# First attention layer of a four-layer graph network: input rows loaded two batches ahead, key projection moved up, first scores of the next batch issued one step sooner

### What does this kernel compute?

```python
h = jnp.maximum(_layernorm(x, axis=-1), 0.0)
q, k, v = proj(Wq, bq), proj(Wk, bk), proj(Wv, bv)      # [B, 4, 512, 32]
attn = jnp.einsum('bhnd,bhmd->bhnm', q, k) * D ** (-0.5)
attn = jnp.where(adj[:, None, :, :] == 0, NEG, attn)
attn = jax.nn.softmax(attn, axis=-1)
out = jnp.einsum('bhnm,bhmd->bhnd', attn, v)            # heads side by side again
out = out @ Wo.T + bo
x = x + layernorm(out) * gamma + beta
```

### What does the change do?

SyncE issues the load of the rows of batch b0+2 at the head of a step, where it issued those of b0, and at the start those of batches 0 and 1; there are four semaphores for them in place of two. TensorE turns the rows of b0 at the end of a step (before: those of b1 in the first round of the next), and ScalarE's ReLU of them follows in the last round. The query projection follows the first score product of round 1, the key projection the last of them. The first four score products of b1 stand in the last round, between the turned probabilities of b2, where they stood at the head of the next step. VectorE and ScalarE do their pieces in the matching order. Nothing of the arithmetic changes.

```diff
         def _(sp):
+            def load_x(b):
+                sp.dma_start(x_rows(X, b)..., dram["x"][b.n:b.n + 1, :, :]...).then_inc(x_got[b.n % 4], 16)
...
-                if b0:
-                    sp.dma_start(x_rows(X, b0)..., dram["x"][b0.n:b0.n + 1, :, :]...).then_inc(x_got[b0.par], 16)
-                    if b0.n == 0:
-                        sp.dma_start(rows[:], dram["rows"]).then_inc(rows_got, 16)
+                if b0 and b0.n == 0:
+                    load_x(Batch(0))
+                    load_x(Batch(1))
+                    sp.dma_start(rows[:], dram["rows"]).then_inc(rows_got, 16)
+                if b0 and b0.n + 2 < BATCH:
+                    load_x(Batch(b0.n + 2))
...
         # VectorE
+                masked_scores(b2, 0, 0)
                 if b0:
-                    dve.wait_ge(x_got[b0.par], 16 * (b0.pair + 1))
+                    dve.wait_ge(x_got[b0.n % 4], 16 * (b0.n // 4 + 1))
                     norm.moments_of(nc, dve, x_tiles(X, b0), b0)
-                masked_scores(b2, 0, 0)
                 masked_scores(b2, 0, 1)
...
+                masked_scores(b2, 3, 3)
+                evacuate(b2, 3, 1)
                 if b3:
                     dve.wait_ge(s["y_ready"], b3.n + 1)
                     post.moments_of(nc, dve, lambda t: y[:, t * DIM:(t + 1) * DIM], b3)
-                masked_scores(b2, 3, 3)
-                evacuate(b2, 3, 1)
-                if b3:
                     post.aggregates(nc, dve, b3)
...
         # ScalarE
                 exponentials(b2, 0, 0)
-                if b1:
-                    rectify(b1)
                 evacuate(b3, 3, 3)
+                if b1:
+                    high_half(b1, "q", qhi, w["bqs"][:, 0:1])
                 exponentials(b2, 0, 1)
...
                 evacuate(b2, 0, 3)
+                if b1:
+                    high_half(b1, "k", khi, w["bk"][:, 0:1])
...
                 exponentials(b2, 3, 2)
+                if b0:
+                    rectify(b0)
                 exponentials(b2, 3, 3)
...
         # TensorE
-                for hd in range(HEADS):
-                    scores(b2, 0, hd)
                 transpose_probs(b3, 3, 3)
-                if b1:
-                    rows_to_columns(b1)
                 scores(b2, 1, 0)
+                if b1:
+                    pe.wait_ge(s["hT_ready"], b1.n + 1)
+                    nc.tensor.matmul(psW[:], w["wqT"][:], hT[:], start=True, stop=True).then_inc(s["q_psum"], 1)
                 transpose_probs(b2, 0, 0)
...
                 scores(b2, 1, 3)
+                if b1:
+                    pe.wait_ge(s["qlo_ready"], b1.n + 1)
+                    nc.tensor.matmul(psW[:], w["wkT"], hT[:], start=True, stop=True).then_inc(s["k_psum"], 1)
...
                 transpose_probs(b2, 2, 3)
+                scores(b1, 0, 0)
                 if b3:
                     pe.wait_ge(s["oT_ready"], b3.n + 1)
...
                 transpose_probs(b2, 3, 0)
+                scores(b1, 0, 1)
                 transpose_probs(b2, 3, 1)
+                scores(b1, 0, 2)
                 weigh(b2, 0, (2, 3))
+                if b0:
+                    rows_to_columns(b0)
                 transpose_probs(b2, 3, 2)
+                scores(b1, 0, 3)
```

More of the change, by code:

```diff
@@ L194, in layer0 @@
         rows_got = k.sem("rows_got")
-        x_got = [k.sem(f"x_got{i}") for i in range(2)]
+        x_got = [k.sem(f"x_got{i}") for i in range(4)]
         adj_got = [k.sem(f"adj_got{i}") for i in range(2)]
@@ L205, in _ @@
         def _(sp):
+            def load_x(b):
+                sp.dma_start(x_rows(X, b).rearrange("p (t c) -> p t c", c=DIM),
+                             dram["x"][b.n:b.n + 1, :, :].rearrange("b (t p) c -> p (b t) c", p=P)
+                             ).then_inc(x_got[b.n % 4], 16)
             def step(found):
                 b0, b1 = found[0], found[1]
-                if b0:
-                    sp.dma_start(x_rows(X, b0).rearrange("p (t c) -> p t c", c=DIM),
-                                 dram["x"][b0.n:b0.n + 1, :, :].rearrange("b (t p) c -> p (b t) c", p=P)
-                                 ).then_inc(x_got[b0.par], 16)
-                    if b0.n == 0:
-                        sp.dma_start(rows[:], dram["rows"]).then_inc(rows_got, 16)
+                if b0 and b0.n == 0:
[4 more added lines that the diff above has]
+                    load_x(Batch(b0.n + 2))
                 if not b1:
@@ L335, in step @@
                 b0, b1, b2, b3 = found
+                masked_scores(b2, 0, 0)
                 if b0:
-                    dve.wait_ge(x_got[b0.par], 16 * (b0.pair + 1))
+                    dve.wait_ge(x_got[b0.n % 4], 16 * (b0.n // 4 + 1))
                     norm.moments_of(nc, dve, x_tiles(X, b0), b0)
-                masked_scores(b2, 0, 0)
                 masked_scores(b2, 0, 1)
+                if b3:
+                    reciprocals(b3)
+                masked_scores(b2, 0, 2)
+                if b1:
+                    low_half(b1, "q", qhi, qlo, w["bqs"][:, 0:1])
+                masked_scores(b2, 0, 3)
+                evacuate(b2, 0, 1)
                 if b0:
                     norm.aggregates(nc, dve, b0)
-                masked_scores(b2, 0, 2)
-                if b3:
-                    reciprocals(b3)
-                masked_scores(b2, 0, 3)
-                evacuate(b2, 0, 1)
                 masked_scores(b2, 1, 0)
+                masked_scores(b2, 1, 1)
                 if b1:
-                    low_half(b1, "q", qhi, qlo, w["bqs"][:, 0:1])
-                masked_scores(b2, 1, 1)
+                    low_half(b1, "k", khi, klo, w["bk"][:, 0:1])
                 masked_scores(b2, 1, 2)
-                if b3:
-                    divided(b3)
+                if b1:
+                    mask(b1)
                 masked_scores(b2, 1, 3)
@@ L359, in step @@
                 masked_scores(b2, 2, 0)
-                if b1:
-                    low_half(b1, "k", khi, klo, w["bk"][:, 0:1])
                 masked_scores(b2, 2, 1)
-                if b1:
-                    mask(b1)
+                if b3:
+                    divided(b3)
                 masked_scores(b2, 2, 2)
@@ L416, in rectify @@
                 act.wait_ge(s["hT_psum"], b.n + 1)
-                if b.n >= 1:
-                    act.wait_ge(s["v_psum"], b.n)
                 nc.scalar.activation(hT[:], psW[:], ACT.Relu).then_inc(s["hT_ready"], 1)
@@ L430, in step @@
                 exponentials(b2, 0, 0)
+                evacuate(b3, 3, 3)
                 if b1:
-                    rectify(b1)
-                evacuate(b3, 3, 3)
+                    high_half(b1, "q", qhi, w["bqs"][:, 0:1])
                 exponentials(b2, 0, 1)
@@ L437, in step @@
                 exponentials(b2, 0, 3)
-                if b1:
-                    high_half(b1, "q", qhi, w["bqs"][:, 0:1])
                 evacuate(b2, 0, 2)
@@ L443, in step @@
                 evacuate(b2, 0, 3)
+                if b1:
+                    high_half(b1, "k", khi, w["bk"][:, 0:1])
                 exponentials(b2, 1, 1)
                 evacuate(b2, 1, 0)
-                if b3:
-                    shares(b3)
                 exponentials(b2, 1, 2)
@@ L451, in step @@
                 evacuate(b2, 1, 2)
-                if b1:
-                    high_half(b1, "k", khi, w["bk"][:, 0:1])
+                if b3:
+                    shares(b3)
                 exponentials(b2, 2, 0)
@@ L531, in turn_shares @@
                 if b1:
-                    pe.wait_ge(s["qlo_ready"], b1.n + 1)
+                    pe.wait_ge(s["klo_ready"], b1.n + 1)
                 else:
@@ L543, in step @@
                 b0, b1, b2, b3 = found
-                for hd in range(HEADS):
-                    scores(b2, 0, hd)
                 transpose_probs(b3, 3, 3)
+                scores(b2, 1, 0)
                 if b1:
-                    rows_to_columns(b1)
-                scores(b2, 1, 0)
+                    pe.wait_ge(s["hT_ready"], b1.n + 1)
+                    nc.tensor.matmul(psW[:], w["wqT"][:], hT[:], start=True, stop=True).then_inc(s["q_psum"], 1)
                 transpose_probs(b2, 0, 0)
@@ L554, in step @@
                 scores(b2, 1, 2)
-                if b1:
-                    pe.wait_ge(s["hT_ready"], b1.n + 1)
-                    nc.tensor.matmul(psW[:], w["wqT"][:], hT[:], start=True, stop=True).then_inc(s["q_psum"], 1)
                 transpose_probs(b2, 0, 2)
                 scores(b2, 1, 3)
+                if b1:
+                    pe.wait_ge(s["qlo_ready"], b1.n + 1)
+                    nc.tensor.matmul(psW[:], w["wkT"], hT[:], start=True, stop=True).then_inc(s["k_psum"], 1)
                 transpose_probs(b2, 0, 3)
@@ L565, in step @@
                 scores(b2, 2, 1)
-                if b3:
-                    turn_shares(b3, b1)
                 transpose_probs(b2, 1, 1)
@@ L570, in step @@
                 transpose_probs(b2, 1, 2)
+                if b3:
```

(6 more changed lines are left out.)

### What did one profiled run look like?

The page is one execution under the profiler, slowest core; times in us unless marked ns, Lnnn a source line. Parts: engine busy times, 40 slices in busy tenths (PEclk is TensorE's granted clock), DMA queues, the critical chain, the costliest instruction groups (busy, mean ns, idle before and its releaser), DMA issues. The chain is left out here.

```text
span 1147.8 us, 20981 instructions
## 1 busy us (share of the span) xinstructions
PE 899.4 (78%) x6118; PEld 683.2 (60%) x6148; DVE 825.2 (72%) x2476; ACT 764.8 (67%) x1683; POOL 582.9 (51%) x884
## 2 busy tenths in 40 slices
PE   2688888888888898278777748898989898667775
PEld 1455555555555565257666736677777677556665
DVE  2456767767676676478888337989898987679993
ACT  1577777777777787187777446766565654288884
POOL 3114444454444423656555368676767674235543
PEclk9989999999999999689999869999999999889999
DMA  6434444334454430333322022121212120001011
GB/s 145 97 86 91 90 87 91 84 83 85 91 111 89 88 74 11 55 56 56 56 40 37 1 37 38 19 38 19 38 19 38 20 38 1 1 11 37 29 39 37
DMA packets 61504, 62.02 MB, mean 54 GB/s; under 512 B 7632, under 2 KB 48592, under 8 KB 61264
## 3 DMA queue, kind: packets, MB, share of 16 engines
q0 software_dynamic: 25344, 25.17, 15.2%
q1 hardware_dynamic: 36048, 35.52, 12.0%
HBM read 56.46 MB, written 4.19 MB: 53 GB/s over the span
## 5 line engine op out<-in xcount | busy, mean ns | idle before, releaser
L403 ACT ACTIVATE att_prob<-att_score,att_low 128x512 f32<-128x512 f32 x256 | 184.1, 720 | 90.4 <-DVE att_low L282 90.3
L496 PE MATMUL att_psT<-all_kept,att_prob 128*128 128x128 f32 x1024 | 166.0, 286 | 39.3 <-ACT att_prob L403 39.1
L496 PEld LDWEIGHTS att_psT<-all_kept,att_prob 128*128 128x128 f32 x1024 | 117.5, 143 | 109.6 <-ACT att_prob L403 84.7
L282 DVE CUSTOM_DVE_ANT_0 att_score<-att_psS,att_away 128x512 f32<-128x512 f32 x256 | 168.8, 676 | 0.6 <-issue 0.6
L1061 DVE COPY_PREDICATED kinds_chosen<-kinds_is_kind,kinds_psS 128x256 f32<-128x256 uint16 x384 | 134.8, 438 | 40.7 <-PE kinds_psS L1186 39.4
L481 PE MATMUL att_psS<-att_ks,att_qs 96*128 96x512 f32 x256 | 115.6, 482 | 33.6 <-DVE att_low L282 12.2
L1184 PE MATMUL kinds_psS<-kinds_hhi,kinds_ahi 128*128 128x512 f32 x256 | 116.9, 457 | 2.3 <-DVE kinds_not_first L1093 0.9
L412 ACT ACTIVATE att_probT<-att_psT 128x512 f32<-128x512 f32 x192 | 112.5, 586 | 3.4 <-PE att_psT L496 1.5
L104 POOL TENSOR_SCALAR att_post_var<-att_post_mv 128x4 f32<-128x4 f32 x16 | 3.1, 193 | 199.1 <-DVE att_post_mv L93 199.1
L1186 PE MATMUL kinds_psS<-kinds_hhi,kinds_alo 128*128 128x512 f32 x256 | 101.3, 396 | 0.0
L1185 PE MATMUL kinds_psS<-kinds_hlo,kinds_ahi 128*128 128x512 f32 x256 | 100.7, 393 | 0.0
(11 more groups left out here) (134 smaller groups left out, 2184.8 us busy)
## 6 DMA issues: line engine op xcount, KB each, us to landing
att_adj<-in_adj POOLq DMA_DIRECT2D x16, 512.0 KB, 6.5
att_qs<-att_qhi SPq DMA_DIRECT2D x128, 64.0 KB, 3.3
att_ks<-att_khi SPq DMA_DIRECT2D x128, 64.0 KB, 2.0
gat_adj<-in_adj POOLq DMA_DIRECT2D x16, 512.0 KB, 5.6
kinds_adj<-in_adj POOLq DMA_DIRECT2D x16, 512.0 KB, 5.6
all_x<-in_x SPq DMA_DIRECT2D x16, 256.0 KB, 3.0
att_qs<-att_qlo SPq DMA_DIRECT2D x64, 64.0 KB, 2.4
att_ks<-att_klo SPq DMA_DIRECT2D x64, 64.0 KB, 2.0
```

What stands on the lines that cost most here:

```text
L282: nc.vector.tensor_tensor_reduce(score[:, hd, :], psS[:, hd, :], away[:, b.par, nt * NODES:(nt + 1) * NODES], 1.0, FAR, ALU.add, ALU.min, ...
L403: nc.scalar.activation(prob[:, g % 2, hd, :], score[:, hd, :], ACT.Exp, bias=low[:, g % 2, hd:hd + 1], scale=-1.0, accum_out=total[:, b.pa ...
L496: last = nc.tensor.transpose(psT[:, hd % 2, mt, :], prob[:, g % 2, hd, mt * P:(mt + 1) * P], c["ident"])
```

### How fast was the old version?

| | |
|---|---|
| median of three runs | 1144.14 us |
| profiled execution, its own time | 1149.65 us |
| its span in the trace | 1147.8 us |
| mean granted TensorE clock | 0.955 of full |
| busy over the span: PE, VectorE, ScalarE, GpSimd | 78%, 72%, 67%, 51% |
| busy from 256 to 284 us (28 us of the first layer): PE, VectorE, ScalarE, GpSimd | 24.15, 18.85, 21.01, 12.56 us |
| VectorE waits for the input rows (`all_x`), 60 to 460 us | 26.0 us, 13 times |
| TensorE's output projection (L601), one batch | 1.06 us |
| one score product (L481) at 281.55 us | 0.48 us |

### What was expected?

The first layer's step was taken as bound by the loop of stacking copies and TensorE's work behind them: 13 steps add 16 us, start gains 4, end loses 3; 1144 + 15, about 1158 us, range 1122 to 1180.

### Did it help?

New time over old: 1.0132, so slower.

The changed kernel takes 1162.33 us (median of four, 1154.86 to 1162.41) where the kernel before took 1144.08 us (median of four): ratio 1.0132, 95% interval 1.0068 to 1.0197. Run again later beside the other experiments it took 1156.32 us against 1148.29 us, ratio 1.0084 (1.0052 to 1.0116). The ratios are estimated over all executions and are not the quotients of the two medians. The changed kernel is slower by about one per cent, 8 to 18 us by the medians.

A forecast was written before the change was run, and what follows sets the result against it.

The forecast's parts named there:

- The bound: First layer: the step is closed by 24 q/k stacking copies on SyncE's queue, 17.25 us, plus 8.37 us to the next.
- the removed wait for input rows: VectorE's wait at the step's start, 1.43 us, is taken away, but the 17.25 us of copies stay.
- the new tail: TensorE's work from first score product to next query halves: at least 9.3 us where 8.4 were.
- the 0.3 us allowed: Added to the step because the ReLU now stands ahead of the last exponential, whose turning precedes the query product.
- The ends: First step gains about 4 us by turning early; the last drain gives about 3 back.
- The way named to the other side: Copies land before TensorE's wait as query halves start earlier; 13 steps end near 1115 us; faster by over 1%: 0.27.

### Why was the prediction right in the end, and where its steps were not?

The forecast was 1158 us, range 1122 to 1180 (its own terms, 16 of steps less 4 at the start and plus 3 at the end, on 1144, give 1159). Measured were 1162.33 us, and 1156.32 us the second time. The main cause of the slowdown is the place of the first four score products of the next batch. In the changed kernel they stand inside the last round, in TensorE's in-order stream, and the first of them waits for all 24 copies that stack queries and keys. With these four alone put back at the head of the next step, the rest of the change kept, the kernel took 1102.88 us where the kernel before took 1147.55. With these four alone moved in the kernel before, it took 1204.07 us. So the rest of the change is worth about 45 us, and the early scores cost more than that.

- **The bound was right.** The forecast said that the step is closed by a loop, 24 copies on one queue (about 17 us) and then TensorE's work up to the next query halves, and not by an engine's sum. With 16 copies in place of 24 from the third batch on and the order untouched, the changed kernel fell to 1111.61 us and its step from 25.76 to 23.76 us.
- **That the removed wait for input rows would not pay out was right.** It had taken 26.0 us of VectorE over 13 steps and is gone. It lay inside the loop, where TensorE waited 12.2 us over 13 steps behind it. But the loop took in the early scores and the rest of the last round in its place: one full-clock step took 25.76 us after, 25.62 before.
- **The length of the new tail was mis-sized.** The forecast added up busy times from the first score product to the next copies and came to at least 9.3 us, with a wait 9.6, and so to a step 1.2 us longer, +16 us over 13 steps. Measured are 8.73 us, 8.37 before. Busy times of consecutive products overlap: from a turning (busy 0.60 us) to the score product behind it only 0.35 us pass. The waits between them were larger than the 0.3 us allowed, 0.28 for a masked score and 0.71 for the last exponential. In the two profiled executions the twelve steps in the middle of the layer together became only 1.96 us longer (321.98 against 320.02 us), drops of the clock included, where the forecast had 14.
- **The ends.** Predicted were 4 us gained at the start and 3 lost at the end. The third batch's copies start 5.61 us earlier (67.63 against 73.24), and from the copies of the last batch but one to the last output sum it takes 79.19 us in place of 70.44, 8.75 more. With the 1.96 us of the middle that is 5.1 us, the whole difference of the two profiled executions (1154.86 and 1149.65 us). In a second trace of the changed kernel the end is 8.04 us longer, in the one with TensorE's wait filled (below), which has no drop there, 6.19. Why the rest of it is longer was not tested.
- **A term was missing: TensorE's clock.** The forecast took a step at the full clock and said nothing of drops. In the changed kernel TensorE idles about 2 us a step at the copies and its granted clock is then found at 1.2 GHz in the tail that everything waits for; 9 of 14 steps had a drop, 6 before. With two products that nobody reads put into that wait, no drop was left in the first layer and the kernel took 1146.04 us, 10.3 under the changed kernel beside it and level with the kernel before (ratio 0.9979, 0.9950 to 1.0007). The other traces agree: none of 14 steps had a drop with the scores back at the head, all 14 with the early scores alone, where TensorE waits 4.35 us. The page "TensorE: Matmul & The Clock Gate" of the Trainium skill, section "HAM oscillation — how this bites in real kernels", describes a matmul loop in which the wait for DMA between pieces of work brings the clock down each time. The trace agrees as to the place, with 0.50 granted right behind 2.3 us that had 0.46 us of work, but here it happens in 9 steps of 14 and not in each.

So +15 us was forecast from 16 us of longer steps, and 8 to 18 us came with another make-up: the middle steps hardly longer, an end that lost more and a start that gained more than reckoned, and a clock that no term named. That the size came out is luck. The 10.3 us are what all drops of the changed kernel cost as the filled wait shows it, not the difference to the kernel before, which has drops of its own. What the loop explains is that the change gains nothing; that the kernel is slower and not level goes, by the filled wait, to the drops that the loop's wait brings. The way named to the other side, copies that land before they are needed, is real: it is what 16 copies gave, 1111.61 us where 1115 was named, though by fewer copies and not, as named, by an earlier start of them.

What stays open: how many drops an execution at the median of the changed kernel has. Both of its traces are of executions under their median, 1154.86 and 1154.59 us. The executions at 1162 us had a mean granted clock of 0.943 to 0.945, and one of 1165.73 us that the median leaves out 0.940, where the traced ones had 0.948 and 0.949; more drops would look like this, but no trace shows them.

### What carries over to other kernels?

An instruction that waits for a transfer should stand in an in-order stream where the transfer has landed, not where its data could first be used: moved one round up, four score products of about half a microsecond each undid a gain of 45 us. Look for the loop that closes a pipeline's step before counting a removed wait as gain: here the wait for input rows, 2 us a step, left the loop and other work of about the same length came into it. To measure the tail of such a loop, take start to start from the timeline and not the sum of busy times.

### What was not expected of the hardware?

A wait of TensorE of about 2 us can cost more than the wait: the stretch behind it ran at 1.2 GHz in 9 steps of 14. 1.88 us of useless products per step made the kernel 10.3 us faster. The page "PSUM — Partial Sum Buffer" of the Trainium skill, section "Engine vs sequencer instructions", says that matmuls start and complete in program order; the trace agrees, with turned probabilities and an output projection held back 1.78 us behind one score product whose data was not there.

Copies of 64 KB from SBUF to SBUF are issued one after another at about 0.62 us each (eight in 4.95 us): 24 took 15.5 to 16 us of the queue in a step of 23 to 26 us.
